# A decoder layer on eight cores: the bias-weight projection made in pairs of quarters, its rows placed by small transfers

**Profiler page.** The page is one execution under the profiler, slowest core; times in us unless marked ns, Lnnn a source line. Parts: engine busy times, 40 slices in busy tenths (PEclk is TensorE's granted clock), DMA queues, the critical chain, the costliest instruction groups (busy, mean ns, idle before and its releaser), DMA issues.

```text
span 341.1 us, 8489 instructions; the slowest of 8 cores (335.0 to 341.1 us)
## 1 busy us (share of the span) xinstructions
PE 318.5 (93%) x2852; PEld 288.6 (85%) x2852; DVE 236.1 (69%) x978; ACT 203.0 (60%) x692; POOL 122.7 (36%) x137
## 2 busy tenths in 40 slices
PE   1798998999999999999999999999999998999993
PEld 1587987989988889899988899999798987888993
DVE  1495666676857576677677786467868758886784
ACT  3465586746685476576663796468538973782110
POOL 1024522441424152243243353333344554356132
PEclk9969999999999999999999999999999999999999
DMA  7977656786600211731130051330010000000001
GB/s 181 227 216 203 186 170 176 253 223 214 169 2 3 62 65 51 233 89 38 45 116 0 34 145 44 116 81 27 25 38 3 2 1 3 33 0 2 3 0 62
DMA packets 19799, 30.19 MB, mean 89 GB/s; under 512 B 2230, under 2 KB 8886, under 8 KB 19758
## 3 DMA queue, kind: packets, MB, share of 16 engines
q1 hardware_dynamic: 19758, 29.67, 29.8%
HBM read 19.96 MB, written 9.70 MB: 87 GB/s over the span
## 4 chain that ended last, share of the span: by engine, by line
PE 70%; DMA 9%; DVE 8%; ACT 5%; issue 3%; POOL 3%; SPq 2%; POOLq 0%; DVEq 0%; ACTq 0%
PE ps_f L583 10%; PE ps_f L584 9%; PE ps_f L585 9%; PE ps_mo L652 8%; PE ps_s L797 8%; PE ps_t L812 7%; PE ps_mo L638 4%; PE ps_av L835 4%; PE ps_av L841 4%; DMA bias_scratch<-c_s 4%; DMA at<-in_wq 3%; ACT prob L947 2%; PE ps_f L693 2%; DVE prob_t L1280 2%; DMA raw<-in_x_t 2%
## 5 line engine op out<-in xcount | busy, mean ns | idle before, releaser
L947 ACT ACTIVATE prob<-prob,low 128x128 f32<-128x128 f32 x256 | 99.6, 391 | 61.2 <-DVE low L1260 60.8
L1368 POOL TENSOR_TENSOR prob<-prob,inv 128x512 f32<-128x512 f32 x64 | 66.8, 1044 | 138.8 <-DVE inv L1269 138.8
L1280 DVE COPY prob_t<-ps_t 128x512 f32<-128x512 f32 x64 | 44.0, 687 | 23.7 <-PE ps_t L812 17.9
L947 ACT ACTIVATION_READ_ACCUMULATOR prob<-prob,low 128x1 f32 x256 | 48.0, 187 | 0.0
L812 PE MATMUL ps_t<-const,prob 128*128 128x128 f32 x256 | 40.3, 280 | 2.9 <-POOL prob L1368 2.6
L812 PEld LDWEIGHTS ps_t<-const,prob 128*128 128x128 f32 x256 | 28.1, 140 | 8.9 <-POOL prob L1368 5.2
L1260 DVE CUSTOM_DVE_ANT_0 prob<-ps_s,bias 128x128 f32<-128x128 f32 x128 | 29.3, 285 | 6.4 <-PE ps_s L797 4.0
L1260 DVE CUSTOM_DVE_ANT_0 prob<-ps_s,const 128x128 f32<-128x128 f32 x128 | 29.3, 284 | 6.1 <-PE ps_s L797 5.7
L652 PE MATMUL ps_mo<-wp_s,at 128*128 128x256 f32 x128 | 29.4, 382 | 0.0
L1077 DVE TENSOR_TENSOR c_s<-const,ps_f 128x512 f32<-128x512 f32 x32 | 21.5, 679 | 11.3 <-PE ps_f L693 7.7
L652 PEld LDWEIGHTS ps_mo<-wp_s,at 128*128 128x128 f32 x128 | 23.7, 190 | 3.4
(11 more groups left out here) (188 smaller groups left out, 897.0 us busy)
## 6 DMA issues: line engine op xcount, KB each, us to landing
bias_scratch<-c_s SPq DMA_DIRECT2D x32, 264.0 KB, 3.3
bias<-bias_scratch SPq DMA_DIRECT2D x32, 256.0 KB, 3.5
raw<-in_x_t SPq DMA_DIRECT2D x4, 256.0 KB, 4.4
at<-in_wv SPq DMA_DIRECT2D x2, 512.0 KB, 7.7
wp_s<-in_wproj SPq DMA_DIRECT2D x2, 512.0 KB, 5.8
xn<-in_x SPq DMA_DIRECT2D x4, 256.0 KB, 3.8
x<-in_wfc_t SPq DMA_DIRECT2D x4, 256.0 KB, 4.4
raw<-in_ctx_t SPq DMA_DIRECT2D x4, 256.0 KB, 4.2
```

Of the source, the lines that this page charges most:

```text
L947: nc.scalar.activation(p[:, h * T:(h + 1) * T], p[:, h * T:(h + 1) * T], ACT.Exp, bias=low[k % 2][:, h:h + 1], scale=-1.0, accum_out=total ...
L1280: nc.vector.tensor_copy(prob_t[k % 2][:, :], TP[:, :]).then_inc(prob_out[kind], 1)
L1368: nc.gpsimd.tensor_tensor(p, p, inv[k % 2][:, :].unsqueeze(2).to_broadcast([P, 4, T]), ALU.mult).then_inc(normed[kind], 1)
```

**Starting point.**

| what | us |
|---|---|
| time, median of 3 runs | 342.43 |
| lowest and highest | 340.89 and 344.03 |
| the profiled execution, its own time | 342.94 |
| span of its slowest core (the trace below is of this core) | 341.1 |
| spans of the 8 cores | 335.0 to 341.1 |
| PE busy (matmul) | 318.5 (93%) |
| VectorE busy | 236.1 (69%) |
| ScalarE busy | 203.0 (60%) |
| GpSimd busy | 122.7 (36%) |

**Task.**

```python
def _attn_forward(X, Wq, bq, Wk, Wv, Wproj, bproj, Wr, br, b_nd):   # 16 heads, dq 64, nb 10
    Q, K, V = heads(X @ Wq + bq), heads(X @ Wk), heads(X @ Wv)      # 256 -> 1024 columns each
    R = heads(X @ Wr + br)                                          # 256 -> 160 columns, 10 a head
    d = arange(t)[:, None] - arange(t)[None, :]
    D_ntT = where(d >= 0, b_nd[:, clip(d, 0, maxlen - 1)], 0.0)
    extra = einsum('bhtn,ntp->bhtp', R, D_ntT)
    W = softmax(Q @ K^T / sqrt(dq) + causal + extra)
    return (W @ V) @ Wproj + bproj

x = layernorm(x + self_attention(x))            # the function above
x = layernorm(x + cross_attention(x, ctx))      # 16 heads of 16, causal
x = layernorm(x + moe(x))                       # 8 experts, top 2
```

**Patch.** The three-fold copy of a quarter's columns is kept only for the two quarters R/0 and R/1 of group 0. The other 14 quarters are made in 7 pairs: one projection with 80 weight columns (two quarters of 40) in the place of two with 120. ScalarE writes the rounded high part of the pair, VectorE the low rest with one instruction, and SyncE then issues three transfers for each quarter, of 40 x 256 elements each, that copy high, low and high to partitions 0, 40 and 80 of the tile r_st; the step C waits for them. The split weights of R shrink from 960 to 320 columns. The weights of Q, K and V are now loaded and split in halves of rows (128 x 1024 each) instead of halves of columns; the raw weights of R come in two transfers. STEPS is laid out anew as a whole, in the opening and everywhere behind it. The diff, cut (the new STEPS is shown by its opening alone):

```diff
--- before.py
+++ after.py
-        "TW/0@0 TC/1@0 SPLIT/0@0 XS@0 TX/0@0 TC/3@0 CONST/0@0 R/0@0",
-        "RS/0@0 CONST/1@0 SPLIT/1@0",
-        "RS/1@0 TC/0@0 TC/2@0 TW/1@0 TW/2@0 R/1@0 SPLIT/2@0 R/2@0 C/0@0 TW/3@0 SPLIT/3@0 TW/4@0 Q/0@0 "
-        "TW/5@0 BW/0@0 C/1@0 TW/6@0 RS/2@0 BR/0@0",
+        "TC/2@0 TX/0@0 XS@0 SPLIT/0@0 CONST/0@0 TC/9@0 TC/0@0",
+        "TW/0@0 CONST/1@0 TC/1@0 TC/3@0 R/0@0 RS/0@0 R/1@0 RS/1@0 R/2@0 C/0@0",
+        "TW/1@0 SPLIT/1@0 TW/2@0",
...
-    12: ("RS/0@2 X1L@0", "WEIGH", ""),
-    13: ("", "SCORE TW/17@0 QX@0", "V/3@1"),
...
-SPLIT_ON_POOL = (4, 6)
+SPLIT_ON_POOL = (3, 5)
...
-        wr_s = pair("wr_s", KC * 4 * R3)
+        wr_s = pair("wr_s", KC * 4 * RW)
...
+        r_parts = [sb(f"r_parts{j}", 2 * N2, F32R) for j in range(2)]
...
+        r_pair = [(t[0:2 * RW, 0:N2], t[0:2 * RW, N2:2 * N2]) for t in r_parts]
...
+        def r_count(it):
+
+            return it[1] if it[2] == 0 else 2 * it[2] + 1 + it[1]
+
+        def r_pair_of(it):
+
+            return r_count(it) - 2
+
+        def wait_r_copied(eng, quarters):
+
+            eng.wait_ge(r_in[0], 48 * ((quarters - 1) // 2))
+            eng.wait_ge(r_in[1], 48 * ((quarters - 2) // 2))
...
-        def half(src, halves_of, c, factor):
-
-            cols = slice(c * HD // 2, (c + 1) * HD // 2)
-            return [(src.rearrange("(k p) n -> p k n", p=P)[:, :, cols],
-                     [t[:, :].rearrange("p (k n) -> p k n", k=KC)[:, :, cols] for t in halves_of], factor)]
+        def chunks(src, halves_of, cols, factor):
+            return [(src[k * P:(k + 1) * P], [t[:, k * cols:(k + 1) * cols] for t in halves_of], factor) for k in range(KC)]
...
-        split_w = whole(wr, wr_s, 4 * R3, 1.0)
-        for c in range(2):
-            split_w += half(wq, wq_s, c, -1.0 / 8.0) + half(wk, wk_s, c, 1.0)
-        split_w += half(wv, wv_s, 0, 1.0) + half(wv, wv_s, 1, 1.0)
+        split_w = [(wr, [t[:, :].rearrange("p (k h r) -> p k h r", k=KC, h=2) for t in wr_s], 1.0)]
+        split_w += chunks(wq, wq_s, HD, -1.0 / 8.0) + chunks(wk, wk_s, HD, 1.0) + chunks(wv, wv_s, HD, 1.0)
...
+        def wr_raw():
+
+            return at[:, 0:KC * 8 * RW].rearrange("p (k n) -> p k n", k=KC)
+
+        def source(n):
+
+            if n:
+                return stage(n)
+            return at[:, 0:KC * 8 * RW].rearrange("p (k h r) -> p k h r", k=KC, h=2)[:, :, :, 2 * RW:4 * RW]
...
+                if n == 0:
+
+                    sp.dma_start(wr_raw()[:, :, 0:2 * R3], wr.rearrange("(k p) n -> p k n", p=P)[:, :, 0:2 * R3]).then_inc(ld_w[0], 16)
+                    return
...
+                elif n == 9:
+                    sp.dma_start(wr_raw()[:, :, 2 * R3:8 * RW],
+                                 wr.rearrange("(k p) n -> p k n", p=P)[:, :, 2 * R3 + 2 * RW:2 * R3 + 4 * RW]).then_inc(ld_wr2, 16)
...
+                    elif what == "RS" and 4 * g + n >= 2:
+
+                        q = 4 * g + n
+                        sp.wait_ge(r_low, q // 2)
+                        need(sp, pe["C"], 2 * (q - 1))
+                        rows = slice((n % 2) * RW, (n % 2 + 1) * RW)
+                        for d, part in enumerate((0, 1, 0)):
+                            sp.dma_start(r_st[n % 2][d * RW:(d + 1) * RW, :].bitcast(F32),
+                                         r_pair[(q // 2 - 1) % 2][part][rows, :].bitcast(F32)).then_inc(r_in[n % 2], 16)
...
-            first_use = {("R", 1): 1, ("R", 2): 1, ("R", 3): 1, ("Q", 1): 2, ("Q", 2): 4, ("K", 1): 3, ("K", 2): 5, ("V", 0): 6,
-                         ("V", 2): 7}
-            first_item = {"RT": EARLY + 1, "QX": EARLY + 2, "KX": EARLY + 3, "VX": X_SPLIT,
+            first_use = {"R": 1, "Q": 3, "K": 5, "V": 7, "RT": EARLY + 1, "QX": EARLY + 2, "KX": EARLY + 3, "VX": X_SPLIT,
...
-                te.wait_ge(ld_w["RQK".index(what)], 16)
                 for k in range(KC):
+                    if what == "R" or k == 0 or what == "K":
+                        te.wait_ge(ld_w[0 if what == "R" else k + (1 if what == "Q" else 3)], 16)
+                    elif what == "Q":
+                        te.wait_ge(ld_w[2], 16)
                     if what == "R":
-                        last = nc.tensor.matmul(F[0:R3, 0:N2], stage(0)[:, k, n * R3:(n + 1) * R3],
+                        last = nc.tensor.matmul(F[0:R3, 0:N2], wr_raw()[:, k, n * R3:(n + 1) * R3],
                                                 cols(raw, k, N2), start=k == 0, stop=k == KC - 1)
                 if what != "R":
                     for j in range(2):
                         c = 2 * n + j
                         for k in range(KC):
                             last = nc.tensor.matmul(F[:, j * N2:(j + 1) * N2],
-                                                    stage("RQK".index(what))[:, k, c * P:(c + 1) * P],
+                                                    stage((1 if what == "Q" else 3) + k)[:, c * P:(c + 1) * P],
...
+                    h = 1 if g == 0 else n
                     for k in range(KC):
-                        last = three(F[0:R3, 0:N2],
-                                     lambda a: wr_s[a][:, (k * 4 + n) * R3:(k * 4 + n + 1) * R3],
+                        last = three(F[0:2 * RW, 0:N2],
+                                     lambda a: wr_s[a][:, (k * 2 + h) * 2 * RW:(k * 2 + h + 1) * 2 * RW],
                                      lambda a: cols(xt[g % 2][a], k, N2), k == 0, k == KC - 1)
...
-                    te.wait_ge(ev_rs, 4 * g + hb + 1)
+                    if 4 * g + hb < 2:
+                        te.wait_ge(ev_rs, hb + 1)
+                    else:
+                        te.wait_ge(r_in[hb % 2], 48 * ((4 * g + hb) // 2))
...
-                    act.wait_ge(pe["R"], 4 * g + n + 1)
-                    need(act, ev_rs, 4 * g + n)
+                    act.wait_ge(pe["R"], r_count(it) + 1)
+                    if r_count(it) >= 2:
+                        j = r_pair_of(it)
+                        if j == 0:
+                            act.wait_ge(br_set, 2)
+                        elif j >= 2:
+                            wait_r_copied(act, 2 * j)
+                        c = 5 if g == 0 else 4 + n
+                        nc.scalar.activation(r_pair[j % 2][0], F[0:2 * RW, 0:N2], ACT.Identity,
+                                             bias=br_s[0:2 * RW, c:c + 1]).then_inc(ev["R"], 1)
+                        return
+                    need(act, ev_rs, n)
...
+                dve.wait_ge(ld_br, 16)
+                by_pair = br_s[:, 0:4].rearrange("p (a b) -> p a b", b=2)
+                nc.vector.tensor_copy(br_s[0:2 * RW, 4:6], by_pair[0:2 * RW, :, 1]).then_inc(br_set, 1)
+                dve.wait_ge(br_set, 1)
+                nc.vector.tensor_copy(br_s[0:RW, 4:6], by_pair[0:RW, :, 0]).then_inc(br_set, 1)
...
-                elif what == "RS":
+                elif what == "R" and r_count(it) >= 2:
+
+                    dve.wait_ge(ev["R"], r_count(it) + 1)
+                    if g == 0:
+                        dve.wait_ge(br_set, 2)
+                    hi, lo = r_pair[r_pair_of(it) % 2]
+                    c = 5 if g == 0 else 4 + n
+                    nc.vector.scalar_tensor_tensor(out=lo, in0=F[0:2 * RW, 0:N2], scalar=br_s[0:2 * RW, c:c + 1], in1=hi.bitcast(F32),
+                                                   op0=ALU.add, op1=ALU.subtract).then_inc(r_low, 1)
+                elif what == "RS" and 4 * g + n < 2:
...
```

More of the change, by code:

```diff
@@ L53 @@
     -7: (
-        "TW/0@0 TC/1@0 SPLIT/0@0 XS@0 TX/0@0 TC/3@0 CONST/0@0 R/0@0",
-        "RS/0@0 CONST/1@0 SPLIT/1@0",
-        "RS/1@0 TC/0@0 TC/2@0 TW/1@0 TW/2@0 R/1@0 SPLIT/2@0 R/2@0 C/0@0 TW/3@0 SPLIT/3@0 TW/4@0 Q/0@0 "
-        "TW/5@0 BW/0@0 C/1@0 TW/6@0 RS/2@0 BR/0@0",
-    ),
[L59 to L79, removed]
-    ),
@@ L81 @@
-    12: ("RS/0@2 X1L@0", "WEIGH", ""),
-    13: ("", "SCORE TW/17@0 QX@0", "V/3@1"),
[L83 to L98, removed]
[41 rows of a table removed]
-    ),
-    68: (
[L142 to L146, removed]
+        "TC/2@0 TX/0@0 XS@0 SPLIT/0@0 CONST/0@0 TC/9@0 TC/0@0",
@@ new lines @@
+        "TW/0@0 CONST/1@0 TC/1@0 TC/3@0 R/0@0 RS/0@0 R/1@0 RS/1@0 R/2@0 C/0@0",
+        "TW/1@0 SPLIT/1@0 TW/2@0",
+    ),
+    -6: ("", "TW/3@0 TW/4@0", "TW/5@0 SPLIT/2@0 BW/0@0 TW/6@0"),
+    -5: ("", "Q/0@0", "TW/7@0 C/1@0 BW/1@0 BW/2@0"),
+    -4: ("BR/0@0 SPLIT/3@0 RS/2@0 C/2@0 SPLIT/4@0 RS/3@0 BR/1@0", "Q/1@0 SPLIT/5@0", "C/3@0"),
+    -3: ("TX/1@0", "", ""),
+    -2: ("", "BR/2@0 TC/4@0", ""),
+    -1: (
+        "BW/3@0 K/0@0 SPLIT/6@0 BW/4@0 TC/6@0 BR/3@0 K/1@0",
+        "BW/5@0 TX/2@0 SCORE RS/0@1 C/4@0 BR/4@0 TW/8@0 BW/6@0 Q/2@0",
+        "K/2@0 SPLIT/7@0",
+    ),
[21 rows of a table added]
+    ),
[56 rows of a table added]
@@ L251, in decoder_kernel @@
         bq_s = sb("bq_s", HD // P)
-        br_s = sb("br_s", 4)
+        br_s = sb("br_s", 6)
         bproj_s = sb("bproj_s", E)
@@ L325, in decoder_kernel @@
         c_split, c_split_lo = sem("c_split"), sem("c_split_lo")
```

(31 more changed lines are left out.)

**Forecast.** The prediction took TensorE to bound the kernel through the first 220 us. It summed 342.4 - 4.9 (matmuls saved) + 0.5 (late copies) = 338.0 us, range 334.5 to 342.5, with 0.62 for faster by over 1%.

**After the run.** Change in run time: -0.75%.

| | before | after |
|---|---|---|
| median of 20 runs, us | 343.62 | 340.66 |
| ratio after to before, 95% interval | | 0.9925 [0.9903, 0.9947] |
| spans of the 8 cores in the profile, us | 335.0 to 341.1 | 331.5 to 338.4 |
| mean span of the 8 cores | 338.1 | 335.8 |
| TensorE busy, mean of the 8 cores | 316.1 | 310.3 |

The median of a kernel is over all its executions; its ratio to before leaves out the few in which the cores of one die ran at a lower clock. The change makes the kernel 0.75% faster, about 2.6 us. TensorE lost 5.8 us of work and gained 3.5 us of idle time. The stages of the slowest core (core 5), columns as in the earlier trace rows: stretch, length, busy us of PE, PE's weight loads, VectorE, ScalarE and GpSimd, then the granted clock, the share of DMA time and GB/s.

The account below looks back on a forecast made before the run.

Parts of the forecast that it names:

- TensorE bounds the kernel, so its saved work comes through: First 220 us: TensorE is the bound, so work it no longer does shortens the span nearly one for one.
- 42 matmuls at 0.116 us: R projections: 14 quarter projections become 7 pair projections of 6 matmuls, taking 4.9 us off TensorE.
- 8.3 us less: VectorE's work on R's quarters, made in 7 pairs: 8.3 us less, off the path and worth little.
- Copies that come late: + 0.5 us: 42 transfers between quarters and their bias: each quarter ready about 3 us later, mostly covered by other projections; 0.5 us added.
- The opening's loads: plus or minus 1 us: Opening: 1 MB of Wq instead of 512 KB before the first Q projection, less for R; plus or minus 1 us.
- New order elsewhere: unknown sign, about 1 us: Order of steps outside the opening: an effect of about 1 us, sign unknown.
- The way to the other side: Three later groups: bias writes or reads behind copies on SyncE, plus landing, stall scores 3 us each; about 347 us.

**Why the prediction was wrong.**

The forecast was 338.0 us from 342.4, a gain of 1.3% that was called likely to be over 1%. Measured were 340.7 against 343.6 us, a gain of 0.75%, ratio 0.9925 [0.9903, 0.9947]. The time lies in the range of 334.5 to 342.5 us, but the gain fell far short: a kernel of 338.0 us would have been 1.6% below the 343.6 us that before takes over 20 runs, and 0.75% is less than half of that. That the time fell in the range is luck in part, since two terms were off by more than 5 us each, one to either side. The transfers cost 7.0 us and not 0.5, and the pairs with the new order were worth 10 us and not 4.9.

**The main cause of the measured outcome.** The small gain is what is left of a large one, because issuing the small transfers holds up the queue that the bias writes need. Pairs and new order together are worth 10 us: with the 42 small transfers left out the kernel took 333.7 us, against 343.8 for the kernel before beside it. The transfers give 7.0 us of that back (340.7; 6.5 to 7.7 us by the ratios of two chips): 4.6 us as idle time of TensorE and 2.3 us as busy time, with the same number of matmuls. Most of this price is the time that they hold SyncE's queue when they are issued, 0.716 us each: issuing them to rows that nobody reads, with no matmul waiting for them, took 338.4 us, and leaving them out with SyncE's waits kept took 333.7 us on the same chip, which makes 4.7 us, the traffic of the transfers included. The other 2 us or so go with the wait of the bias matmul (the step C) for them to land.

**TensorE bounds the kernel, so its saved work comes through: borne out, but not shown alone.** 42 matmuls at 0.116 us were forecast as 4.9 us; TensorE's mean busy time fell by 5.8 us, from 316.1 to 310.3, which also holds changes of its clock. The net gain was smaller because idle time rose by 3.5 us, from 22.0 to 25.5. With the transfers left out it was 308.0 us busy and 20.9 idle. No run changes the number of matmuls and nothing else. VectorE's mean busy time fell by 6.1 us, from 236.9 to 230.8, where 8.3 us less were forecast.

**"Copies that come late: + 0.5 us": this term failed.** It was mis-sized by more than ten times; the runs put 7.0 us in its place. The forecast had counted how long a transfer takes to land (some 3 us; one that can be read near 160 us took 1.97 us), found other projections to run meanwhile, and listed the issue as "42 transfers on SyncE's queue" without a duration. The landing, which it looked at, is the smaller part. The issue was not to be read from the number of KB either: the kernel's 264 KB bias writes hold the queue for a median of 0.35 us, a transfer of 40 KB for 0.72.

**How it reaches TensorE.** Between 19.2 and 22.5 us, by core, SyncE begins to issue the first six transfers, one after another in 4.7 us. In the chain that ended last they stand as lines of 0.7 us each (core 0), followed by the next bias write and its landing:

```profile
24.93 0.71 SPq L582
25.69 0.71 SPq L582
26.44 0.71 SPq L582
...
30.42 6.01 DMA bias_scratch<-c_s
```

The bias tile has two buffers, so VectorE's next eviction waits for that write, PSUM stays full, and TensorE stands still: 2.4 us on core 3, with another 1.8 us for the next x, whose load also stands behind the transfers. That this write takes 6 to 7 us to land is no effect of the transfers: with them left out and SyncE's waits kept it took as long (6.9 us on core 5 against 7.1), but it was begun earlier, at 23.8 instead of 28.3 us. TensorE's granted clock is then at the lower of its two levels (0.50 of full speed, 1.2 GHz, on core 5 from 36 to 42 us, where TensorE had stood still for 2.5 us just before):

```profile
34.00:36.00 2.00, 0.00 (x0) 0.00 (x0) 0.58 (x1) 0.00 (x0) 0.00 (x0) 0.80 0.90 329
36.00:38.00 2.00, 1.84 (x8) 1.84 (x9) 1.57 (x10) 1.65 (x9) 0.00 (x0) 0.50 0.87 256
38.00:40.00 2.00, 2.00 (x12) 2.00 (x11) 0.50 (x2) 0.95 (x2) 0.00 (x0) 0.50 0.74 194
```

TensorE is "busy" there with 12 matmuls in 2 us, where 19 run from 48 to 50 us, so a part of the loss hides in the busy time and is not in the idle time at all. Between 20 and 50 us the mean granted clock was 1.00 in each stretch of ten us without the transfers; with them it was 0.89 from 30 to 40 us and 0.96 from 40 to 50. The Trainium skill, "TensorE: Matmul & The Clock Gate", Part 1, says that the throttled state is the default and that activity lifts it; the trace agrees, with 0.50 right behind the gap and 0.99 from 42 us on.

**"The opening's loads: plus or minus 1 us": nothing speaks against it.** The first matmul did start later (9.6 us into the span, 7.1 before, on the slowest core; 9.1 and 8.0 in the mean of the cores). With R's weights loaded first it started at 5.7 us in the mean, but by 50 us TensorE had done no more matmuls (260 against 268), and the ratio to before was 0.9896 [0.9837, 0.9955] against 0.9925, the same within the intervals. The larger load of Wq was not tried by itself.

**"New order elsewhere: unknown sign, about 1 us", and 0 in the sum: too small.** Without the transfers the kernel gained 10 us where 42 matmuls are 4.9. Of the other 5 us, 2.8 are in the opening, where TensorE had done 320 matmuls by 50 us and the kernel before 294; where the rest is was not followed. With the pairs and their transfers in the order of before, the kernel took 347.4 us (ratio 1.0103), against 0.9925 with the new order and loads: 1.8 points, or 6 us. The new order without the pairs was 1.4% slower than before (348.5 us), a run in which four pieces of VectorE's work had also been moved. So neither run with one half of the change alone gained anything, though the second is no clean test. The order is not a side term: with the transfers in, the pairs are a loss in the old order and a gain with the new order and its loads.

**The way to the other side was named rightly, and priced as if it were unlikely.** The prediction said that bias writes and reads would stand behind the transfers in SyncE's strict order, and put the case at 347 us if that stalled three groups for 3 us each. That mechanism is what happened, but in the opening and not in the three later groups: by 50 us TensorE had done 268 matmuls with the transfers and 320 without, which at 0.108 us each makes 5.6 of the 7.0 us. Five of these 52, some 0.5 us, stood at 20 us already, about when the first transfer is issued, and go with an earlier first matmul in that execution. A smaller stall lies near 160 us, where the step C waits for a transfer that has just been issued (core 0):

```profile
161.87 0.72 SPq L582
162.64 1.97 DMA r_st<-r_parts
164.61 0.14 issue
164.75 0.47 PE ps_f L740 x2
```

Mean idle time of TensorE from 140 to 180 us was 1.5 us with the transfers, 0.5 when they were issued but the step C did not wait for them.

What stays open: whether another queue, or another place in this one, would take the transfers at less cost was not tried. The 2 us of landing come from runs on different chips. The 4.7 us were not parted into queue and traffic by a run; that they are the queue rests on the equal landing of the write above.

**What to carry to other kernels.**

When work moves from a busy engine to transfers, price the issue as well as the landing: read from the trace how long one issue holds its queue, multiply, and look at what stands behind it in that queue, above all where the pipeline is filling. A queue that is idle on average (here 30 of 340 us are added) still delays the chain if six issues come in a row ahead of the write that frees a buffer. And an order that was laid out for other work must be judged with the change, not beside it: the pairs lost 1% in the old order and won 0.75% in the new.

**What the runs showed of the hardware.**

- Issue time on SyncE's queue did not follow the size: 0.716 us (706 to 826 ns) for a copy of 40 KB between two tiles of the on-chip memory, with 40 rows, against 0.35 us for a write of 264 KB with 128 rows to DRAM. What makes the small one dearer was not tried. The Trainium skill, "DMA: Bandwidth & Descriptors", section "Issuing engines are not separate DMA queues", calls the time on the sequencer to initiate a DMA "usually small relative to the DMA itself". Here it was 0.72 us beside a landing of 1.97 us, over a third of it, and six in a row held the queue for 4.67 us. Issuing made the larger part of the cost (4.7 of 7.0 us).
- The matmul behind one with 80 columns of weights starts as late as behind one with 120 (0.12 and 0.11 us at full clock, 0.21 us in the opening in both), so a pair takes TensorE no longer than a quarter did.
- A stall costs TensorE more than its idle time. With the same 2810 matmuls its mean busy time was 310.3 us with the transfers and 308.0 without, where the granted clock stayed at 1.00 from 20 to 50 us.
